# Two homes for the transposed tokens, banks of the residual freed one by one, and border work of the windowed attention moved to GpSimd

## What was changed

The loop over chunks is written out, so all indices are constants. `hT` has two copies, by the chunk's parity. The two transposes of the next tokens come earlier in slot 7, and the order in which the two projection banks are used there is changed. The layernorm of the next tokens comes earlier (VectorE: moments in slot 0, variances in slot 1, roots and normalisation in slot 2 rather than slots 1, 2, 3 and 4), its square root is a power on GpSimd rather than a table function of ScalarE, and GpSimd's modulation is at the head of slots 3 and 6 rather than at the end of 5 and 6. The residual is split: VectorE multiplies by the gate, GpSimd adds, and the output projection waits only for the gating of the bank that it writes. Extra semaphore increments ("carrier") of some waits are gone. `half` holds each head's part at the partitions of its sum.

```diff
-        hT = [sb(f"hT{s}", [P, KD, CH], F32R) for s in ("hi", "lo")]
+        hT = [[sb(f"hT{i}{s}", [P, KD, CH], F32R) for s in ("hi", "lo")] for i in range(2)]
...
-        for w in range(SLOTS):
+        for w in range(SLOTS - 1):
             USES += [("klo", w), ("qlo", w)] + [("vlo", n) for n in VALUES[w]]
-        USES += [("hlo", k) for k in range(KD)]
+        USES += [("klo", SLOTS - 1), ("hlo", 0), ("qlo", SLOTS - 1), ("hlo", 1)]
...
-            with eng.Fori(1, NG - 1) as g:
+            for g in range(NG):
                 for w in range(SLOTS):
-                    slot(counts(eng, g), counts(eng, g + 1), g, w, lambda i: True, True)
+                    slot(counts(eng, g), counts(eng, g + 1), g, g % 2, w, lambda i: g > 0 or i >= 0, g + 1 < NG)
...
+            def root(need):
+                need("var", 1, apart=True)
+                nc.gpsimd.tensor_tensor(rstd[:], var[:], minus_half[:], ALU.pow).then_inc(S["rs"], 1)
+            def add_residual(need, t):
+                need("xr", 0)
+                need("res1", t + 1 - CT, apart=True)
+                nc.gpsimd.tensor_tensor(xr[:, t, :], xr[:, t, :], gated[:, t % 2, :], ALU.add).then_inc(S["res2"], 1)
...
-            def slot(need, nxt, g, w, live, more):
+            def slot(need, nxt, g, par, w, live, more):
+                if more and w == 2:
+                    root(nxt)
+                if w in (4, 5) and live(-1):
+                    add_residual(need, 2 * (w - 4))
+                    add_residual(need, 2 * (w - 4) + 1)
+                if more and w in (3, 6):
+                    modulate(nxt, g + 1, 2 * (w // 6))
+                    modulate(nxt, g + 1, 2 * (w // 6) + 1)
                 if live(w - 1):
                     normalise(need, w - 1, 0)
...
-                if more and w in (5, 6):
-                    modulate(nxt, g + 1, 2 * (w - 5))
-                    modulate(nxt, g + 1, 2 * (w - 5) + 1)
...
-                nc.scalar.activation(rstd[:], var[:], ACT.Sqrt).then_inc(S["sd"], 1)
...
-            def residual(need, g, t):
+            def gate(need, g, t):
 
                 need("wo", 0)
-                need("xr", 0)
                 need("res2", t - 1 - CT)
                 nc.vector.tensor_tensor(gated[:, t % 2, :], b_wo[t // 2][:, D * (t % 2):D * (t % 2) + D],
                                         of_batch(g - 1, 2), ALU.mult).then_inc(S["res1"], 1)
-                need("res1", t + 1 - CT)
-                nc.vector.tensor_tensor(xr[:, t, :], xr[:, t, :], gated[:, t % 2, :], ALU.add).then_inc(S["res2"], 1)
...
+                if live(w) and w == SLOTS - 1:
+                    k_lo(need, w)
                 if live(w - 1):
                     ttr(need, w - 1, 0)
...
+                if more and w == SLOTS - 1:
+                    h_lo(nxt, 1 - par, 0)
...
+                if w == 4 and live(-1):
+                    gate(need, g, 2)
...
+                if live(w) and w == SLOTS - 1:
+                    q_lo(need, w)
+                if more and w == SLOTS - 1:
+                    h_lo(nxt, 1 - par, 1)
...
                 if w == 3 and live(-1):
-                    residual(need, g, 0)
+                    gate(need, g, 0)
+                    gate(need, g, 1)
...
             def out_proj(need, i):
                 need("olo", i + 1)
-                if i == 0:
-                    need("res2", 0)
                 for t in range(CT):
+                    if i == 0 and t % 2 == 0:
+                        need("res1", t + 2 - CT)
...
                 if live(w - 1):
                     scores(need, w - 1, 0)
+                if more and w == SLOTS - 1:
+                    h_transposes(need, nxt, 0)
...
                     scores(need, w - 1, 1)
                 if more and w == SLOTS - 1:
-                    h_transposes(need, nxt, 0)
+                    h_transposes(need, nxt, 1)
                 if live(w - 4):
                     out_proj(need, w - 4)
                 if live(w - 2):
                     transposes(need, w - 2, 2)
-                if more and w == SLOTS - 1:
-                    h_transposes(need, nxt, 1)
```

More of the change, by code:

```diff
@@ L175, in windowed_attention @@
         ident = sb("ident", [P, P], F32)
-        mask = sb("mask", [P, NC, KW], BF16)
+        mask = sb("mask", [P, 2, KW], BF16)
         mask0 = sb("mask0", [P, KW], BF16)
@@ L244, in _ @@
                 nc.gpsimd.affine_select(out=mask[:], in_=mask[:], compare_op=ALU.is_ge, fill=NEG, base=0,
-                                        pattern=[[0, NC], [1, KW]], channel_multiplier=-1).then_inc(s_m, 1)
+                                        pattern=[[0, 2], [1, KW]], channel_multiplier=-1).then_inc(s_m, 1)
                 pool.wait_ge(s_m, 2)
                 nc.gpsimd.affine_select(out=mask[:], in_=mask[:], compare_op=ALU.is_ge, fill=NEG, base=WIN,
-                                        pattern=[[0, NC], [-1, KW]], channel_multiplier=1).then_inc(s_m, 1)
+                                        pattern=[[0, 2], [-1, KW]], channel_multiplier=1).then_inc(s_m, 1)
                 pool.wait_ge(s_m, 3)
@@ L259, in windowed_attention @@
         var = sb("var", [P, CT], F32)
+        minus_half = sb("minus_half", [P, CT], F32)
         gated = sb("gated", [P, 2, D], F32)
@@ L274, in windowed_attention @@
         pT = [[sb(f"pT{i}{s}", [P, 2, CT * KW], F32R) for s in ("hi", "lo")] for i in range(2)]
-        half = sb("half", [DH, 2, CH], F32)
+        half = sb("half", [P, CH], F32)
         o_sum = sb("o_sum", [P, CH], F32)
@@ L282, in windowed_attention @@
         b_wo = [bank("b_wo0"), bank("b_wo1")]
-        names = ("nwt x xr bn ag var sd rs xn hm h hT hhi hlo vp vhi vlo vhalo s ttr exp rc pn t thi tlo pv oc oa ohi olo wo "
+        names = ("nwt x xr bn ag var rs xn hm h hT hhi hlo vp vhi vlo vhalo s ttr exp rc pn t thi tlo pv oc oa ohi olo wo "
                  "pq pk qhi qlo khi klo krest ksave mask res1 res2 out bn2 ag2 mvc init carrier").split()
         S = {n: sems.take("wa_" + n) for n in names}
-        PER = dict(x=16, xr=16, bn=CT, ag=CT, nwt=3, var=1, sd=1, rs=1, xn=CT, hm=CT, h=CT, hT=KD, hhi=KD, hlo=KD,
+        PER = dict(x=16, xr=16, bn=CT, ag=CT, nwt=3, var=1, rs=1, xn=CT, hm=CT, h=CT, hT=KD, hhi=KD, hlo=KD,
                    vp=2 * CT, vhi=2 * CT, vlo=2 * CT, vhalo=32, s=2 * HP, ttr=HP * CT, exp=HP * CT, rc=HP * CT,
@@ L294, in windowed_attention @@
         begin_counts(nc, [S[n] for n in PER])
-        INIT = 5
+        INIT = 6
         block = ctx.enter_context(nc.Block())
@@ L310, in need @@
             def need(name, n, apart=False):
[L311 to L315, removed]
+                if g * PER[name] + n > 0:
+                    eng.wait_ge(S[name], START + g * PER[name] + n)
             return need
@@ L320, in chunks @@
             begin(counts(eng, 0), 0)
-            for w in range(SLOTS):
-                slot(counts(eng, 0), counts(eng, 1), 0, w, lambda i: i >= 0, True)
-            with eng.Fori(1, NG - 1) as g:
+            for g in range(NG):
                 for w in range(SLOTS):
-                    slot(counts(eng, g), counts(eng, g + 1), g, w, lambda i: True, True)
-            for w in range(SLOTS):
-                slot(counts(eng, NG - 1), None, NG - 1, w, lambda i: True, False)
+                    slot(counts(eng, g), counts(eng, g + 1), g, g % 2, w, lambda i: g > 0 or i >= 0, g + 1 < NG)
             for w in range(4):
-                slot(counts(eng, NG), None, NG, w, lambda i: i < 0, False)
+                slot(counts(eng, NG), None, NG, 0, w, lambda i: i < 0, False)
         def of_batch(g, row):
-            b = (g >> (NC.bit_length() - 1)) & (NB - 1)
-            return bc[:, row, bass.ds(b, 1), :].rearrange("p o d -> p (o d)")
+            return bc[:, row, g // NC, :]
         BLOCKS = [(0, WIN, 0)] + [(WIN + KW * t, KW if t < CT - 1 else P, P * t) for t in range(CT)]
@@ L341, in load_x @@
                 nxt("hT", 0)
-                sp.dma_start(xa[:], A["x"][:, bass.ds(m * CT, CT), :]).then_inc(S["x"], 16)
+                sp.dma_start(xa[:], A["x"][:, m * CT:(m + 1) * CT, :]).then_inc(S["x"], 16)
             def load_residual(need, g):
@@ L346, in load_residual @@
                 need("bn2", 0)
-                sp.dma_start(xr[:], A["x"][:, bass.ds(g * CT, CT), :]).then_inc(S["xr"], 16)
+                sp.dma_start(xr[:], A["x"][:, g * CT:(g + 1) * CT, :]).then_inc(S["xr"], 16)
             def value_halo(need, part):
@@ L356, in store @@
                 need("res2", 0)
-                sp.dma_start(x1[:, bass.ds((g - 1) * CT, CT), :], xr[:]).then_inc(S["out"], 16)
+                sp.dma_start(x1[:, (g - 1) * CT:g * CT, :], xr[:]).then_inc(S["out"], 16)
             load_x(counts(sp, 0), 0)
             sp.wait_ge(S["init"], INIT)
[L361 to L366, removed]
+            for g in range(NG):
+                if g + 1 < NG:
+                    load_x(counts(sp, g + 1), g + 1)
                 value_halo(counts(sp, g), 0)
```

(150 more changed lines are left out.)

2 lines of the change are left out of this document (removed).

## The computation

```python
h = _layernorm(x, axis=-1) * (1 + ca) + sa          # x: 2 x 2048 x 256, f32
q = (h @ Wq).reshape(B, S, 16, 64); k = ...; v = ...
scores = jnp.einsum('bihd,bjhd->bhij', q, k) * scale
allowed = (j <= i) & (j >= i - 64)
attn = jax.nn.softmax(jnp.where(allowed, scores, min), axis=-1)
x = x + ga * (jnp.einsum('bhij,bjhd->bihd', attn, v).reshape(B, S, 1024) @ Wo)
...
```

## Where the time went without the edit

| | before |
|---|---|
| time, median of 3 runs | 2295.86 us (2287.61 to 2310.41) |
| profiled execution | 2291.21 us, span 2289.5 us |
| TensorE busy | 2007.7 us (88%) |
| VectorE busy | 1665.3 us (73%) |
| ScalarE busy | 1458.0 us (64%) |
| GpSimd busy | 870.3 us (38%) |
| first transposes of tokens for a chunk, first and last chunk | at 60.1 and 786.8 us |

### Its profile

How to read it: one execution, slowest core, us unless ns; L and a number is a source line. 1 busy time by engine, 2 the same in 40 slices (tenths; PEclk the granted TensorE clock), 3 DMA queues, 4 the chain that set the end, 5 groups by cost and what they waited for, 6 DMA issues and landing times. The chain is left out here.

```text
span 2289.5 us, 48706 instructions
## 1 busy us (share of the span) xinstructions
PE 2007.7 (88%) x13983; PEld 1746.1 (76%) x13983; DVE 1665.3 (73%) x4189; ACT 1458.0 (64%) x3617; POOL 870.3 (38%) x1569
## 2 busy tenths in 40 slices
PE   2889898989889898479999999899999978779997
PEld 1677777777777777358888888688988867568886
DVE  3567777777677666578888887688888857634668
ACT  2567676766767666248888886588887843335452
POOL 2243434334243433004544552154545434460505
PEclk7899999999999999689999999999999985989998
DMA  3100000000010000610000000000000012143645
GB/s 124 29 15 15 25 14 24 23 20 19 19 33 6 24 15 10 240 64 1 0 0 0 0 0 0 1 1 0 0 0 0 0 49 83 56 159 112 196 130 162
DMA packets 66377, 95.42 MB, mean 42 GB/s; under 512 B 7472, under 2 KB 56496, under 8 KB 66096
## 3 DMA queue, kind: packets, MB, share of 16 engines
q1 hardware_dynamic: 60080, 76.97, 10.4%
q0 software_dynamic: 6144, 16.79, 2.2%
HBM read 51.00 MB, written 38.54 MB: 39 GB/s over the span
## 5 line engine op out<-in xcount | busy, mean ns | idle before, releaser
L398 POOL TENSOR_SCALAR wa_prob<-wa_prob,wa_rinv 128x192 f32<-128x192 f32 x512 | 242.5, 489 | 520.6 <-DVE wa_rinv L567 520.6
L1098 ACT CAST la_pThi<-la_b_t 128x512 fp32r<-128x512 f32 x512 | 292.9, 588 | 139.1 <-PE la_b_t L1414 131.0
L1169 DVE TENSOR_TENSOR la_pTlo<-la_b_t,la_pThi 128x512 fp32r<-128x512 f32 x520 | 346.7, 684 | 42.8 <-ACT la_pThi L1098 40.3
L1037 POOL TENSOR_SCALAR la_prob<-la_prob,la_rinv,la_level 128x1024 f32<-128x1024 f32 x256 | 305.6, 1205 | 77.6 <-DVE la_rinv L1280 77.6
L1271 DVE TENSOR_REDUCE la_nmax<-la_b_s 128x1 f32<-128x1024 f32 x256 | 311.4, 1217 | 22.8 <-PE la_b_s L1403 22.8
L1414 PE MATMUL la_b_t<-la_ident,la_prob 128*128 128x128 f32 x2048 | 302.8, 276 | 12.0 <-DVE la_pTlo L1169 5.7
L1111 ACT ACTIVATE la_prob<-la_b_s,la_nmax 128x1024 f32<-128x1024 f32 x256 | 288.4, 1127 | 7.6 <-DVE la_nmax L1271 5.7
L1414 PEld LDWEIGHTS la_b_t<-la_ident,la_prob 128*128 128x128 f32 x2048 | 234.5, 141 | 63.7 <-DVE la_pTlo L1169 36.1
L1423 PE MATMUL la_b_o<-la_pThi,la_v_st 128*128 128x256 f32 x1024 | 270.0, 297 | 0.0
L1423 PE MATMUL la_b_o<-la_pTlo,la_v_st 128*128 128x256 f32 x1024 | 254.4, 282 | 0.0
L1403 PE MATMUL la_b_s<-la_khi,la_q_now 128*128 128x512 f32 x512 | 220.4, 430 | 13.5 <-ACT la_prob L1111 13.5
(11 more groups left out here) (318 smaller groups left out, 5330.2 us busy)
## 6 DMA issues: line engine op xcount, KB each, us to landing
x_sorted<-la_zeros SPq DMA_DIRECT2D x10, 1024.0 KB
ex_arena<-x_sorted SPq DMA_DIRECT2D x80, 128.0 KB, 2.4
y_sorted<-ex_arena SPq DMA_DIRECT2D x80, 128.0 KB
ex_arena<-in_experts SPq DMA_DIRECT2D x9, 768.0 KB, 4.1
wa_xa<-in_x SPq DMA_DIRECT2D x8, 512.0 KB, 5.2
wa_v_st<-wa_v_st SPq DMA_DIRECT2D x16, 256.0 KB
wa_xr<-in_x SPq DMA_DIRECT2D x8, 512.0 KB, 3.9
x_scratch<-wa_xr SPq DMA_DIRECT2D x8, 512.0 KB, 2.7
```

The source lines that it names most:

```text
L398: x = nc.gpsimd.tensor_scalar(p, p, rinv[:, r, hd:hd + 1], 1.0, ALU.mult, ALU.mult)
L1037: nc.gpsimd.tensor_scalar(p, p, rinv[:, h:h + 1], level[:, h, j:j + 1], ALU.mult, ALU.mult).then_inc(S["pn"], 1)
L1098: nc.scalar.copy(pT[0][:, 4 * j:4 * j + 4, h % 2, :], b_t[j % 2][:].rearrange("p (k n) -> p k n", k=4)).then_inc(S["thi"], 1)
L1169: return nc.vector.tensor_tensor(out, psum, hi.bitcast(F32), ALU.subtract)
```

## On the chip

The edit saved 3.7% of the run time.

The changed kernel takes 2211.59 us (median, 2206.82 to 2217.26) against 2295.29 us for the kernel before in the same runs: a ratio of 0.9631, 95% interval 0.9602 to 0.9661, or 83.7 us less. The profiled execution took 2207.73 us.

The account below looks back on a forecast made before the run. TensorE sets the pace in the windowed attention, so at most its 11.67 us idle per chunk can go. Terms 8 + 17 + 11 + 13 + 2 = 51 us, less some 6, take 2296 to 2251 us; range 2222 to 2284.

Parts of the forecast that it names:

- five border waits: TensorE's waits at the chunk border for the tokens' low part (18.8 us), residual (18.4), q (12.9), v (9.0) and modulation (8.6).
- terms for modulation, tokens, q and residual: At the chunk border, the gains counted from shorter TensorE waits of 8.6, 18.8, 12.9 and 18.4 us: 8, 17, 11, 13.
- The deduction: In slot 2, VectorE with normalisation, two value parts and its usual work becomes late, giving back some 6 us.
- The way to the other side: In slots 3 and 6, GpSimd's modulations ahead of softmax normalisation delay probability transposes by up to 41 us, giving 2305 us.

## Afterwards

### Why the prediction was wrong

**What decided the outcome.** The kernel went from 2295.29 to 2211.59 us mainly because TensorE, which sets the pace in the windowed attention, hardly waits at the border of chunks any more and is no longer clocked down behind those waits: between the two traces, 83.5 us apart, 63.3 us of its idle time and 14.9 us of its busy time in this stage are gone. A smaller part is the square root that left ScalarE. Put back on the changed kernel alone, the single copy of the tokens with the old border order and old layernorm times costs 43.7 us, the whole residual on VectorE 34.6 us, the square root on ScalarE 17.7 us: together 96.0 us. The old kernel with only its loop written out took 2308.75 us, 97.2 us more than the changed one, and 16.8 us more than with its loop. So these three hold nearly all of the gain over the written-out old kernel. That their sum comes so near to 97.2 is partly luck: with the first two put back together the kernel took 2297.21 us, 85.6 more and not 78.3, which leaves 11.5 us, and not 17.7, for the square root, the partitions of the half sums and the order of two value parts. What a loop would do to the changed kernel was not tried.

**The place was right.** The prediction named TensorE as the engine that sets the end and five border waits of 67.7 us as the prize. TensorE's waits that the profile lists from 100 to 830 us fell from 76.2 to 20.0 us, by 56.2; it had counted 51. The terms for modulation, tokens, q and residual (8, 17, 11 and 13 us) were each near what vanished (8.6, 18.8, 12.9 and 15.1).

**The step that failed: busy time was taken as fixed.** The prediction said that a chunk can win at most its 11.67 us of TensorE's idle time, and its sum counted waits alone, some 7 us a chunk: TensorE's busy time at a granted clock of 0.98 stood in it as it was, so what a faster clock gives was put at nothing, without a reason. A chunk lost 11.76 us, 9.54 of idle time and 2.22 of busy time (94.17 to 91.95 us), as the clock rose to 1.00; over the stage busy time fell by 14.9 us. In the old kernel the wait for the residual left TensorE busy 0.93 of 4 us, and in the next 4 us the clock was 0.59. With the whole residual put back on VectorE the clock fell there again, and of the 34.6 us that this cost, the traces show 17.8 in that wait, 7.7 in waits for the probabilities and 6.0 in busy time. A granted clock of 0.50 is 1.2 GHz and one of 1.00 is 2.4 GHz. The Trainium skill, "TensorE: Matmul & The Clock Gate", Part 1, says in general that half rate is the engine's default, to which it falls after idling, and that activity releases it. The rows agree in kind: stretches at one level show 0.50 or 1.00, and 0.50 follows a wait; but not every such wait is followed by it.

**A second step: the square root was priced at nothing.** The old kernel alternated it with the exponential on ScalarE and loaded 16 function tables of 1.283 us in this stage; the changed one loads one. The Trainium skill, "ScalarE: Activation LUTs", section "Table sets: the hidden batching unit", puts the two functions in different sets and so a load at every change; the loads seen agree. The Trainium skill, same page, section "What ACT_TABLE_LOAD costs", adds a drain of 1.38 us to each load; the trace does not show it: the next function starts 0.01 us after the load ends. ScalarE is busy 65% of the span, yet with the root put back on it TensorE's waits for VectorE's low parts of the probabilities went from 8.0 to 22.4 us in this stage and the time rose by 17.7 us: the delay passed down a fixed order of three engines.

**The deduction did not occur.** 6 us were given back because VectorE would be the late one in slot 2. TensorE's waits for low parts of the probabilities are new, but in a whole chunk they are 0.8 us, where 1.3 us of idle time without a shown releaser stood before.

**The way to the other side did not open.** The prediction's slower case had GpSimd's modulations delay the softmax normalisation and with it the probability transposes, 41 us. TensorE waited for GpSimd's probabilities once, for 0.3 us; GpSimd still idled 401.9 us ahead of the normalisation.

**By size:** 51 less 6 made 45 us. The profiles are 83.5 us apart: 56.2 us of the listed waits, 14.9 us of busy time in the stage, 7.1 us of other idle time in it, nearly all outside the 100 to 830 us of that list, and 5.3 us behind it, where the kernel was not changed. The lower end of the range lay 10 us above the result.

**What stays open.** The same waits are followed by a fall of the clock at some borders and not at others. The waits for the tokens' and q's low parts, 18 and 13 us over seven borders, are followed by a fall at one border in the old kernel, at all seven with its loop written out (20.8 us more busy time in the stage), at all seven with one copy of the tokens put back alone (30.2 us more than the changed kernel) and at four with the old layernorm times put back as well (16.0 us more). Which difference decides was not tried. Nor was the order of the two value parts, or the partitions of the half sums, alone.

### What to carry to other kernels

Where TensorE sets the pace, price a wait by the granted clock of the stretch behind it too, and read busy time at a clock under 1.00 as part of what can be won. Price what leaves an engine with idle time by the fixed order behind it: two table loads a chunk on an engine 65% busy were worth 17.7 us. When the transposes of the next tokens move ahead, their producers have to move too: with one of the two put back alone the kernel lost 56.7 or 46.0 us, with both put back 43.7, so neither half wins anything without the other.

### What the runs showed that was not expected

Writing the loop out, with all waits kept, made the old kernel 16.8 us slower, although 2062 instructions fewer ran (48706 to 46644): the clock fell at borders where it had stayed up. And undoing more cost less: one copy of the tokens alone cost 56.7 us, one copy with the old layernorm times 43.7.
